# Three-part splitting of the gate and bias columns moved from VectorE to GpSimd, with block 0's first layer re-ordered around it

**Profile.** The page is one execution under the profiler, slowest core; times in us unless marked ns, Lnnn a source line. Parts: engine busy times, 40 slices in busy tenths (PEclk is TensorE's granted clock), DMA queues, the critical chain, the costliest instruction groups (busy, mean ns, idle before and its releaser), DMA issues.

```text
span 214.3 us, 3579 instructions; the slowest of 8 cores (211.4 to 214.3 us)
## 1 busy us (share of the span) xinstructions
PE 189.1 (88%) x1288; PEld 129.5 (60%) x1288; DVE 165.7 (77%) x385; ACT 145.4 (68%) x228; POOL 163.2 (76%) x188
## 2 busy tenths in 40 slices
PE   1169999993899999999999999999999999899970
PEld 0035855762655578666765778566866685577750
DVE  3168986999989999799489583955298769978953
ACT  2157779995069967799556562765699998699700
POOL 3314929991986399977899989899979997998950
PEclk9999999999999999999999999999999999999965
DMA  4898800030003000000000000030000000200112
GB/s 123 224 255 297 246 12 0 3 98 3 0 0 101 0 2 0 3 0 0 0 3 0 0 3 0 0 101 0 0 2 5 0 2 3 98 0 3 49 49 99
DMA packets 7554, 9.55 MB, mean 45 GB/s; under 512 B 496, under 2 KB 6896, under 8 KB 7536
## 3 DMA queue, kind: packets, MB, share of 16 engines
q1 hardware_dynamic: 7392, 9.31, 14.2%
q10 hardware_dynamic: 144, 0.02, 0.1%
HBM read 7.22 MB, written 2.10 MB: 44 GB/s over the span
## 4 chain that ended last, share of the span: by engine, by line
PE 52%; DVE 25%; ACT 10%; issue 4%; DMA 3%; POOL 3%; SPq 0%; DVEq 0%; ACTq 0%; POOLq 0%
PE ring L1156 18%; PE acc L1156 18%; PE front L1156 5%; DVE g1T_lo L1053 4%; DMA wret_raw<-L_attn_W_ret_dram 3%; PE front L1250 3%; ACT g2T_hi L664 2%; PE front L1138 2%; DVE ret L910 2%; ACT ring L602 2%; PE acc L1149 2%; DVE acc L946 2%; DVE qproj L833 1%; ACT square L619 1%; DVE bn_h L877 1%
## 5 line engine op out<-in xcount | busy, mean ns | idle before, releaser
L1156 PE MATMUL acc<-w_hi,g1T_hi 128*128 128x256 f16 x128 | 34.9, 273 | 4.5 <-DVE g1T_lo L1053 4.5
L630 ACT ACTIVATE ring<-ring,b_full,w_scale 128x512 f32<-128x512 f32 x32 | 23.9, 747 | 19.1 <-PE ring L1156 19.1
L420 POOL TENSOR_TENSOR work<-work,square 128x512 f32<-128x512 f32 x26 | 33.0, 1270 | 5.0 <-ACT square L619 2.8
L1156 PE MATMUL acc<-w_lo,g1T_hi 128*128 128x256 f16 x128 | 34.9, 273 | 0.0
L1156 PE MATMUL acc<-w_hi,g1T_lo 128*128 128x256 f16 x128 | 34.9, 273 | 0.0
L1053 DVE SCALAR_TENSOR_TENSOR g1T_lo<-ring,part_inv,g1T_hi 128x512 f16<-128x512 f32 x32 | 23.5, 738 | 11.5 <-ACT g1T_hi L634 11.5
L977 DVE SCALAR_TENSOR_TENSOR g2T_lo<-ring,gate_col,g2T_hi 128x512 f16<-128x512 f32 x32 | 23.8, 744 | 5.5 <-ACT square L619 3.1
L1156 PE MATMUL ring<-xhT_hi,w_hi 128*128 128x512 f16 x64 | 24.3, 379 | 0.3 <-ACT xhT_hi L563 0.3
L1156 PE MATMUL ring<-xhT_hi,w_lo 128*128 128x512 f16 x64 | 24.2, 379 | 0.0
L602 ACT ACTIVATE ring<-ring 128x512 f32<-128x512 f32 x32 | 19.1, 596 | 6.1 <-PE ring L1156 6.1
L1156 PE MATMUL acc<-qproj,g2T_hi 128*128 128x256 f16 x96 | 22.8, 278 | 0.3 <-DVE g2T_lo L977 0.3
(11 more groups left out here) (224 smaller groups left out, 484.2 us busy)
## 6 DMA issues: line engine op xcount, KB each, us to landing
x_in<-x_dram SPq DMA_DIRECT2D x3, 512.0 KB, 3.6
out_dram<-y SPq DMA_DIRECT2D x6, 256.0 KB, 2.2
w_raw<-L_attn_W_dram SPq DMA_DIRECT2D x1, 1024.0 KB, 10.6
x<-L_attn_W_dram SPq DMA_DIRECT2D x1, 1024.0 KB, 16.0
wfc_raw<-L_ffn_W_fc_dram SPq DMA_DIRECT2D x1, 1024.0 KB, 19.7
wproj_raw<-L_ffn_W_proj_dram SPq DMA_DIRECT2D x2, 512.0 KB, 14.8
rows<-rows_dram SPq DMA_DIRECT2D x1, 640.0 KB, 14.9
x_in<-x_dram SPq DMA_DIRECT2D x2, 256.0 KB, 3.1
```

The costliest lines, as they stand in the source:

```text
L420: pool.tensor_tensor(total, total, square[:, square_home(b, c)], ALU.add).then_inc(sq_added, 1)
L630: act.activation(g[:], g[:], ACT.Gelu_apprx_tanh, bias=b1_full[:, c:c + 1], scale=w1_scale[:, 0:1]).then_inc(gelu1, 1)
L1156: mm = pe.matmul(dst, lhsT, rhs, start=first and n == 0, stop=last and n == len(parts) - 1, **kw)
```

**Starting point.**

| what | us |
|---|---|
| time, median of 3 runs | 215.11 |
| the profiled execution, its own time | 215.98 |
| its span, slowest core (core 4) | 214.3 |
| spans of the 8 cores | 211.4 to 214.3 |
| TensorE matmul busy | 189.1 (88%) |
| VectorE busy | 165.7 (77%) |
| GpSimd busy | 163.2 (76%) |
| ScalarE busy | 145.4 (68%) |

**Reference program.**

```python
# x: (16, 1024, 256); H = 256, F = 1024
x  = x + L0_attn(_layernorm(x))
x  = x + L0_ffn(_layernorm(x))

def L0_attn(x):
    sig = sigmoid(x @ W_ret + b_ret)
    ret[t] = 0.5 * sig[t] + 0.5 * ret[t - 1]          # a scan over the sequence
    h   = layernorm(x + ret) * ln1_scale + ln1_bias
    ffn = gelu_tanh(h @ W1 + b1) @ W2 + b2
    return layernorm(h + ffn) * ln2_scale + ln2_bias

def L0_ffn(x):                                        # ternary weights
    h = layernorm(gelu(x @ absmean(W_fc).T)) * ln_w + ln_b
    return h @ absmean(W_proj).T
```

**Modification.** VectorE's `three_parts` becomes a list of GpSimd instructions, placed behind the normalisation of block 2's input, and `first_bias(1)` goes behind it and the root of z. `output_scales` goes behind block 1's hidden normalisation, and block 0's `add_bias` ahead of `bias_rows`. Both halves of `w2_high`, `w2_low` and of the projection's absolute sums run before block 0's first layer. Block 1's residual and h moments come at chunk 3 instead of 4, the ternary halves of `W_fc` at chunks 4 of block 0 and 0 of block 1 instead of 5 and 6 of block 0, block 2's x moments at chunk 6 instead of 7, and the transposes of block 1's `xhat` ahead of the last down product of block 0 instead of behind it.

```diff
-TANH_SECOND_AT, SCAN_SECOND_AT, BACK_SECOND_AT, STATX0_AT = 1, 1, 4, 7
+TANH_SECOND_AT, SCAN_SECOND_AT, BACK_SECOND_AT, MOMENTS_SECOND_AT, STATX0_AT = 1, 1, 4, 3, 6
-BELOW_AT = {(0, 3): (0, 0), (0, 4): (0, 1), (1, 1): (1, 0), (1, 3): (1, 1)}
+BELOW_AT = {(0, 3): (0, 0), (0, 7): (0, 1), (1, 1): (1, 0), (1, 3): (1, 1)}
@@ GpSimd
+            def three_parts():
+
+                pool.wait_ge(parts_zeroed, 1)
+                pool.wait_ge(scales_done, 5)
+                sources = [(src, n * P // 2, rest[:, n * FC:(n + 1) * FC])
+                           for n, src in enumerate((gate_col, lnb_scaled))]
+                for src, at, _ in sources:
+                    pool.tensor_scalar(parts[:, :, at], src[:], 1.0, None, ALU.mult).then_inc(parts_split, 1)
+                pool.wait_ge(parts_split, 2)
+                for src, at, left in sources:
+                    pool.tensor_tensor(left, src[:], parts[:, :, at], ALU.subtract).then_inc(parts_split, 1)
+                pool.wait_ge(parts_split, 4)
+                for _, at, left in sources:
+                    pool.tensor_scalar(parts[:, :, at + 1], left, 1.0, None, ALU.mult).then_inc(parts_split, 1)
+                pool.wait_ge(parts_split, 6)
+                for _, at, left in sources:
+                    pool.tensor_tensor(parts[:, :, at + 2], left, parts[:, :, at + 1], ALU.subtract)\
+                        .then_inc(parts_ready, 1)
@@ bias_rows
-                pool.wait_ge(loaded["rows"], 16)
@@ first_layers
                 hidden_normalised(1)
+                output_scales()
                 next_x(2)
+                three_parts()
+                inverse_root("z", 0)
                 first_bias(1)
-                inverse_root("z", 0)
                 pick_rows()
@@ GpSimd, ahead of block 0
             w1_low(1)
-            output_scales()
+            pool.wait_ge(loaded["rows"], 16)
+            add_bias(0)
             bias_rows()
-            add_bias(0)
@@ ScalarE, step
-                    if k == 0 and c == 0:
-                        w2_high(1)
@@ ScalarE, ahead of block 0
             abs_sums_fc()
-            abs_sums_proj(0)
+            for half in range(2):
+                abs_sums_proj(half)
             high_parts(0, xhT_hi, xh_transposed, xh_hi, ring_banks(2))
             act.wait_ge(w2_scaled, 1)
-            w2_high(0)
-            abs_sums_proj(1)
+            for half in range(2):
+                w2_high(half)
@@ VectorE (its three_parts is taken out)
-            setup_parts = {(0, 0): [thresholds], (0, 2): [lambda: w2_low(1)], (0, 3): [three_parts],
-                           (0, 5): [lambda: ternary(0, 0)], (0, 6): [lambda: ternary(0, 1)],
+            setup_parts = {(0, 0): [thresholds], (0, 4): [lambda: ternary(0, 0)], (1, 0): [lambda: ternary(0, 1)],
                            (1, 4): [lambda: ternary(1, 0)], (1, 6): [lambda: ternary(1, 1)]}
@@ first_out
+                if k == 0:
+                    dve.wait_ge(scales_done, 1)
@@ VectorE, step
-                    if c == back_at(k) and runs(k + 1):
+                    if c == (MOMENTS_SECOND_AT if k == 0 else RET_AT) and runs(k + 1):
                         residual_in(k + 1)
@@ VectorE, ahead of block 0
-            w2_low(0)
+            for half in range(2):
+                w2_low(half)
@@ TensorE, step
-                    if k == 0 and c == FC + LAG - 1:
+                    if k == 0 and c == FC + LAG - 2:
                         pe.wait_ge(xhat_ready, nth(1, 1, 1))
                         transposes(xhat, xh_transposed)
```

More of the change, by code:

```diff
@@ L211, in preln_retention_ffn_ternary_kernel @@
         below_done = [sem("below_done0"), sem("below_done1")]
-        parts_zeroed, parts_ready, picks_ready = sem("parts_zeroed"), sem("parts_ready"), sem("picks_ready")
+        parts_zeroed, parts_split, parts_ready, picks_ready = (
+            sem(n) for n in ("parts_zeroed", "parts_split", "parts_ready", "picks_ready"))
         part_sums, parts_copied, part_totals, ternary_rows_ready = (
@@ L834, in ternary @@
                                          ALU.is_gt, ALU.subtract).then_inc(ternary_done, 1)
[L836 to L852, removed]
             def copy_parts():
```

**Predicted.** The prediction took VectorE to bound block 0's first layer from about 48 us on. Its terms, -4.5 us, -0.3 us and +0.5 us, summed to -4.3 us: 210.8 us, range 209.6 to 213.0.

**Effect.** The kernel now needs 1.3% less time.

The changed kernel takes 212.71 us (median, 212.04 to 212.93), the kernel before 215.12 us in the same rounds. The ratio is 0.9872, with a 95% interval of 0.9833 to 0.9912: it is faster by 2.4 us by the medians, 2.8 us by the ratio.

A forecast was written before the change was run, and what follows sets the result against it.

The forecast's parts named there:

- TensorE waits in block 0 for low parts held up by work on VectorE: Block 0's first layer: all four TensorE waits for `g1T_lo` should go, -4.5 us.
- earlier moments and earlier transposes hide the last step of block 0: End of block 0: transposes ahead of the last down product, ScalarE's `xhT_hi` hidden behind it, -0.3 us.
- the two terms: Block 0's gains: -4.5 us for the removed `g1T_lo` waits and -0.3 us for the hidden `xhT_hi`.
- the split costs GpSimd about 2.5 us: GpSimd takes 8 small operations of 0.28 us, about 2.5 us with gaps, in time that it gains.
- The sum of what works against the gain: GpSimd's W1 low part colliding with W2's second half, or `xhat` or block 2's `x0` just late: +0.5 us.
- The collisions looked for: GpSimd's W1 low part may collide with W2's second half; with possibly late `xhat` or `x0`, +0.5 us.
- the ternary piece costs 1.2 us of VectorE, mostly in slack: Block 1: one ternary piece sent there costs VectorE 1.2 us, mostly in slack.
- what TensorE gains reaches the end when nothing comes in between: Time TensorE gains in block 0 should reach the end, as TensorE is later busy 40.00 of 40 us.
- The strongest way to slower: GpSimd's late list makes VectorE and TensorE stand in block 1 longer than block 0 gained: about 216 us; slower 0.05.

**Why the prediction was right in direction and too large.**

The forecast was 210.8 us, with a range of 209.6 to 213.0; measured were 212.71 us. The gain was forecast as 4.3 us and is 2.4 us by the medians, 2.8 us by the ratio of 0.9872 (0.9833 to 0.9912).

**The main cause.** The kernel became faster because VectorE no longer splits the gate and bias columns in block 0's first layer, where TensorE stood for VectorE's low parts. The split was long there because of what ran beside it: two of its eight small pieces took 1.68 and 2.30 us beside GpSimd's two long `h_res` pieces, while their twins right behind took 0.17 and 0.16 us. With that move alone, all else as before, the time from block 0's first up product to block 1's fell from 29.2 to 24.8 us, and the kernel took 212.47 us (ratio 0.9897, 0.9861 to 0.9934), no worse than the whole change as far as the time can tell. The whole change brought the stretch to 23.6 us. The gain at the end is only half of that, because in block 1 VectorE came late with the scan of block 2's gates. GpSimd's `x_bias` sum, now behind the root of z, ran at the same time as VectorE's four pieces x<-z,mv_z,rows, and these took 3.65 us instead of 1.73 us. TensorE stood 2.1 us for the scan. Putting the sum ahead of the split and the root, and nothing else, brought the pieces to 1.66 us, that wait to 0.9 us, and the stretch from block 0's first up product to TensorE's last instruction from 173.45 to 171.07 us (176.13 us in the kernel before).

**Step by step.**

- That TensorE waits in block 0 for low parts held up by work on VectorE, and that about 4.5 us of it would go: right. All four waits are gone. The prediction named the split's two slow pieces, but not why they were slow: they were VectorE held up by GpSimd. The part that was credited to the split is shown by the run with the split alone, 4.5 us; the other 1.1 us came with the rest of the change, and was not divided further.
- That earlier moments and earlier transposes hide the last step of block 0, worth 0.3 us: right as far as seen. On the page `xhat` was done at 52.0 us, as forecast, and on core 1 the 0.3 us that TensorE stood for `xhT_hi` are gone. Block 0 became 5.6 us shorter, against the 4.8 us of the two terms; where the other 0.8 us come from stays open.
- That the split costs GpSimd about 2.5 us: right, 2.15 us measured. That this falls in time that GpSimd gains, with no price, does not hold where the bias sum is kept ahead of the root. With the split alone moved, VectorE stood 1.29 us in front of the four pieces x<-x,rstd_z,x_bias until GpSimd's root `rstd_z` came, and the stretch behind block 0 grew from 146.89 to 148.34 us.
- The sum of what works against the gain, +0.5 us, is the step that failed. The price on core 1 was 2.9 us, 149.84 us behind block 0 instead of 146.89. The collisions looked for were those in block 0 (the low parts of W1 and W2) and a late `xhat` or `x0`. The first of these cost little: VectorE's two pieces of W2's low part took 2.92 us together on core 1, where one alone takes 1.28 us, and TensorE did not stand for them. The one that mattered, the `x_bias` sum against VectorE's pieces x<-z,mv_z,rows, was not looked for, though the diff swaps this sum and the root on GpSimd's list.
- That the ternary piece costs 1.2 us of VectorE, mostly in slack: not shown either way. With it put back alone the scan ended 0.8 us sooner, but the time, 212.12 us, does not tell that kernel from the changed one. With the bias sum first and the split behind the root, the piece in block 1 is the better place (210.08 us against 210.99 to 212.61 us): with it in block 0, VectorE came to the `qproj` piece early enough to run it beside GpSimd's `h_res` product, at 3.50 us instead of 1.28.
- That what TensorE gains reaches the end when nothing comes in between: right. VectorE's and GpSimd's lists in block 1 did come in between. From block 2's first up product on the kernels agree within 0.6 us (103.6 to 104.2 us on the cores read), and with the bias sum first and the split behind the root of z only 0.2 us of 5.6 was given back, at 210.08 us and a ratio of 0.9768.

**The strongest way to slower** that was named, GpSimd's list making block 1 late, exists: it is the 1.29 us above and the 1.9 us that VectorE stood with the bias sum and the ternary piece both put back. In the kernel as changed the root stands ahead of the bias sum and is done at 59.62 us on core 1, before VectorE asks for it, and in no kernel did this wait grow to what block 0 gained.

That 212.71 us still lies inside the range is in part luck: block 0 gained 0.8 us more than the sum had, and the price behind it came by a path that was not among its terms.

**What to carry to other kernels.**

Before a long piece is moved, see what it runs beside: most of what the split cost VectorE was time spent behind GpSimd's long pieces. When work is moved off VectorE to GpSimd, list what GpSimd's long two-input pieces will now run beside, and not only the length of what is moved: a 2.35 us sum cost VectorE 1.9 us, and through it TensorE over 2 us, while the eight moved pieces cost 2.15 us of GpSimd's own time. Put a small result that another engine waits for (a root) ahead of work that nobody needs soon, and a long sum where the other engine reads from PSUM. Removing one wait starts a later piece sooner, and it may then meet a new neighbour; read the next stage of the trace after each step.

**What the runs showed of the hardware.**

- Pieces of VectorE that read two operands of SBUF and pieces of GpSimd hold each other up for whole instructions. The ones seen: the 128x1024 `qproj` piece 1.28 us alone, 3.50 us beside the `h_res` product; four 128x256 pieces x<-z,mv_z,rows 1.66 to 1.73 us alone, 3.09 to 3.87 us beside the `x_bias` sum; a 128x8 subtraction 0.16 us alone, 2.30 us beside `h_res`; W2's 128x1024 low part 1.28 us alone, 3.12 us beside `x_bias`. A 128x8 cast, with one operand in SBUF, was held too: 0.17 us alone, 1.68 us beside `h_res`. All this time shows as busy time of VectorE, not as a wait. It was GpSimd that lost when VectorE came first: `var_eps_z`, 0.19 us, took 1.24 us beside the 1.28 us `qfc` piece. In the kernel before, on core 1, VectorE's batch statistics of z (four pieces, 1.41 us) and two `g1T_lo` pieces, with one operand in PSUM (1.38 us), ran beside the same `x_bias` sum and were no longer than elsewhere. The Trainium skill says in SBUF — State Buffer, "Who interferes with whom", that a VectorE instruction with two SBUF inputs contends with a GpSimd instruction that reads SBUF, and that one with at most one SBUF input, outside the modes that use two ports for one tensor, does not. It calls this an exclusive lock, in which the order of issue decides who blocks, and it counts casts among the operations that can enter a two-port mode. The traces here agree, by the numbers above, though no run shows the mode of the cast.
- A late operand can cost more than the wait. On cores 1, 2, 4 and 5 of the changed kernel TensorE stood 1.4 and 0.7 us close together, and the granted clock was 0.75 to 0.83 in the next two stretches of 4 us, with 128x512 products at 0.63 us instead of 0.38; that is the lower of the clock's two levels, 1.2 instead of 2.4 GHz, for part of them. On cores 0, 3, 6 and 7, with two waits of at most 0.8 us there, it stayed at 1.00. The stretch behind block 0 was 149.8 to 149.9 us on the former and 148.6 to 148.7 us on the latter; 0.6 us of the difference is the longer wait, and the clock can account for the other 0.6 us (an estimate by difference). With the bias sum first the clock did not fall there on any core.
